# Logits evicted by VectorE with a running maximum, and a third threshold probe on ScalarE

**Profiler page.** The page is one execution under the profiler, slowest core; times in us unless marked ns, Lnnn a source line. Parts: engine busy times, 40 slices in busy tenths (PEclk is TensorE's granted clock), DMA queues, the critical chain, the costliest instruction groups (busy, mean ns, idle before and its releaser), DMA issues. The chain is left out here.

```text
span 2502.8 us, 33050 instructions
## 1 busy us (share of the span) xinstructions
PE 2015.0 (81%) x10174; PEld 1607.9 (64%) x10174; DVE 1567.8 (63%) x4792; ACT 1106.6 (44%) x1670; POOL 813.6 (33%) x2288
## 2 busy tenths in 40 slices
PE   5899994999999998689999999999971430407998
PEld 4677773777777786476677667766751320407997
DVE  3656568555566551587788778877889839502332
ACT  4333331333333323767767776777671100103443
POOL 0000000000000000467666766676674100072443
PEclk9999996999999999899999999999985765558999
DMA  3111110111111112112111211111100026036886
GB/s 103 56 60 60 60 47 22 51 60 60 60 60 60 60 60 73 55 44 64 60 55 46 64 60 55 46 64 58 43 7 3 9 64 214 13 114 179 208 215 147
DMA packets 72716, 177.47 MB, mean 71 GB/s; under 512 B 8160, under 2 KB 49568, under 8 KB 72224
## 3 DMA queue, kind: packets, MB, share of 16 engines
q1 hardware_dynamic: 61488, 160.25, 20.2%
q0 software_dynamic: 10992, 14.61, 3.0%
HBM read 148.02 MB, written 26.81 MB: 70 GB/s over the span
## 5 line engine op out<-in xcount | busy, mean ns | idle before, releaser
L558 ACT COPY L<-bank 128x512 f32<-128x512 f32 (+1 forms) x416 | 191.1, 516 | 373.5 <-PE bank L514 373.3
L497 PE MATMUL bank<-X,adj 128*128 128x257 f32 x1352 | 351.0, 389 | 0.0
L497 PE MATMUL bank<-Xf,adj 128*128 128x257 f32 x1352 | 350.9, 392 | 0.0
L567 ACT ACTIVATE AT<-bank 128x512 f32<-128x512 f32 (+1 forms) x364 | 196.6, 572 | 325.0 <-PE bank L453 323.9
L465 PE MATMUL bank<-Xa,AT 128*128 128x256 f32 x1352 | 324.7, 383 | 3.9 <-ACT AT L567 3.9
L465 PE MATMUL bank<-X,AT 128*128 128x256 f32 x1352 | 323.2, 380 | 0.0
L497 PEld LDWEIGHTS bank<-Xf,adj 128*128 128x128 f32 x1352 | 250.3, 192 | 93.3 <-issue 59.5
L497 PEld LDWEIGHTS bank<-X,adj 128*128 128x128 f32 x1352 | 247.8, 191 | 90.9 <-issue 57.1
L341 POOL MEMSET st<- 128x1 f32 x52 | 5.2, 99 | 917.9 <-ACT E L589 893.5
L465 PEld LDWEIGHTS bank<-Xa,AT 128*128 128x128 f32 x1352 | 249.3, 192 | 34.3 <-ACT AT L567 5.1
L465 PEld LDWEIGHTS bank<-X,AT 128*128 128x128 f32 x1352 | 247.1, 191 | 29.5
(11 more groups left out here) (363 smaller groups left out, 3560.7 us busy)
## 6 DMA issues: line engine op xcount, KB each, us to landing
adj<-in_adjT SPq DMA_DIRECT2D x104, 832.0 KB, 4.6
W1u<-in_W1e SPq DMA_DIRECT2D x59, 512.0 KB, 4.3
xgs<-xg SPq DMA_DIRECT2D x59, 129.0 KB, 2.9
h_dram<-hb SPq DMA_DIRECT2D x52, 128.0 KB, 4.6
W2e<-in_W2e SPq DMA_DIRECT2D x1, 4096.0 KB, 17.4
Xf<-in_x SPq DMA_DIRECT2D x1, 3328.0 KB, 12.4
hx<-h_dram SPq DMA_DIRECT2D x26, 128.0 KB, 4.5
xs<-h_dram SPq DMA_DIRECT2D x1, 3328.0 KB, 13.2
```

Source lines behind the costliest of these rows:

```text
L497: last = pe.matmul(psR[n % 2][:, 0:D + 1], adj[:, j // HALF, j % HALF, :], (X0 if n < T else Xf1)[:, j, :], start=(j == 0), stop=(j == T - 1))
L558: act.copy(L[:, :].rearrange("p (j s n) -> p j s n", s=2, n=P)[:, g0:g0 + n, side, :], psL[side][:, 0:n * P].rearrange("p (j n) -> p j n", ...
L567: act.activation(AT[:, n % NAT, 0:w, :], psT[n % 2][:, 0:w * P].rearrange("p (y n) -> p y n", y=w), ACT.Relu).then_inc(t_ev, 1)
```

**Old kernel.**

- time, median of 3 (lowest to highest): 2503.54 us (2500.76 to 2503.81)
- profiled execution, its span: 2504.8 us, 2502.8 us
- PE busy, whole span: 2015.0 us (81%)
- DVE busy: 1567.8 us (63%)
- ACT busy: 1106.6 us (44%)
- POOL busy: 813.6 us (33%)
- 1500 to 1700 us, in step 1: PE / DVE / ACT / POOL busy: 186.78 / 165.53 / 144.50 / 138.62 us
- granted TensorE clock in that stretch: 1.00
- starts of two successive L684 passes: 1500.06 and 1535.83 us

**Task.**

```python
for n in range(2):
    q = Xa @ W1.T @ W2.T;  k = Xa @ W3.T
    probs = softmax(q @ k.T)                      # N x N
    keep the largest entries of each row, until their sum reaches 0.9
    A = probs * mask / rowsum(probs * mask)
    Xf = R @ Xf                                   # R: normalised adjacency + I
    Xa = A @ Xa
    Z = Z + Xf @ U1[n].T + Xa @ U2[n].T
h = layernorm(X + Z)                              # then x + h, layernorm, 8 experts, top 2
```

**Patch.** In step 1 only. VectorE evicts the logits with a multiply by 1.0 and a maximum over each eviction in `accum_out`; a reduction over eight values gives the row's maximum, in place of the pass over L. ScalarE no longer evicts step 1's logits. The third probe, a pass of VectorE (L893), becomes a mass and a count pass of ScalarE. ScalarE's steep pass (the mask, M) moves ahead to group 5 of the transposed evictions, and the first two probes stand together behind them. GpSimd's aim for block k+2 moves ahead of the first halving for block k+3.

```diff
 # GpSimd
+                    pool.wait_ge(third, 2 * i + 2)
+                    link(pool.tensor_scalar(q(4), pr[:, p, 1:2], float(N), 0.5, ALU.add, ALU.mult))
+                    link(pool.tensor_scalar(tg[:, 1:2], q(4), t, pr[:, p, 0:1], ALU.mult, ALU.add))
-                    pool.wait_ge(lasted, i + 1)
-                    link(pool.tensor_copy(tg[:, 1:2], m3[:, p:p + 1]))
...
                     if there(k + 3):
                         begin(k + 3)
-                        halve(k + 3, 0)
                     if there(k + 2):
                         aim(k + 2)
+                    if there(k + 3):
+                        halve(k + 3, 0)
                     if there(k + 3):
                         halve(k + 3, 1)
 # ScalarE
                         if g == 1 and there(j):
                             queries(1, j)
+                        if g == 1 and there(k + 2):
+                            probe_mass(k + 2, 2)
                         if g == 2 and there(k - 1):
                             take_rows(1, k - 1)
+                        if g == 2 and there(k + 2):
+                            probe_count(k + 2, 2)
                         if g == 3 and there(k + 3):
                             exponentials(1, k + 3)
-                        if g == 5 and there(k + 3):
-                            probe_mass(k + 3, 0)
+                        if g == 5 and there(k + 1):
+                            steep(k + 1)
                     if there(k + 3):
-                        probe_count(k + 3, 0)
-                    if there(j):
-                        take_logits(1, j, 0)
-                    if there(k + 1):
-                        steep(k + 1)
-                    if there(j):
-                        take_logits(1, j, 1)
-                    if there(k + 3):
-                        probe_mass(k + 3, 1)
-                    if there(j):
-                        take_logits(1, j, 2)
-                    if there(k + 3):
-                        probe_count(k + 3, 1)
-                    if there(j):
-                        take_logits(1, j, 3)
+                        for x in range(2):
+                            probe_mass(k + 3, x)
+                            probe_count(k + 3, x)
 # VectorE
+                def take_logits(i, r):
+                    g0, n = SIDES[r]
+                    if r == 0:
+                        dve.wait_ge(e_ok, T + i)
+                    for side in range(2):
+                        x = 2 * r + side
+                        dve.wait_ge(lg_ps, (T + i) * NCH + x + 1)
+                        dve.tensor_scalar(L[:, :].rearrange("p (j s n) -> p j s n", s=2, n=P)[:, g0:g0 + n, side, :],
+                                          psL[side][:, 0:n * P].rearrange("p (j n) -> p j n", n=P), 1.0, None,
+                                          ALU.mult, ALU.max, accum_out=mxs[:, x:x + 1]).then_inc(lg_ev, 1)
+
+                def row_limit(i):
+                    p = i % 2
+                    dve.wait_ge(lg_ev, (T + i + 1) * NCH)
+                    link(dve.tensor_reduce(c(15), mxs[:, :], AX.X, ALU.max))
+                    dve.tensor_scalar(nm[:, p:p + 1], c(15), -1.0, LN16, ALU.mult, ALU.add).then_inc(cl_ok, 1)
...
-                            if there(k + 3):
-                                largest(1, k + 3)
                             if there(k + 1):
                                 select(1, k + 1)
+                                search(1, k + 1)
+                                keep(1, k + 1)
                             if there(k - 1):
                                 sums(1, k - 1)
-                            if there(k + 2):
-                                last_probe(k + 2)
-                            if there(k + 1):
-                                search(1, k + 1)
-                                keep(1, k + 1)
+                            if there(k + LEAD[1]):
+                                for x in range(len(SIDES)):
+                                    take_logits(k + LEAD[1], x)
+                                row_limit(k + LEAD[1])
```

More of the change, by code:

```diff
@@ L229, in build @@
         ones = sb("ones", [P, WIN])
+        mxs = sb("mxs", [P, NCH])
         nm = sb("nm", [P, 2])
@@ L258, in build @@
         ntb = sb("ntb", [P, 2])
-        m3 = sb("m3", [P, 2])
         pr = sb("pr", [P, 2, 2])
@@ L263, in build @@
         spill = x0_flat[:, NP:2 * NP].bitcast(mybir.dt.bfloat16)
-        dump, dump_v = spill[:, 0:N], spill[:, NP:2 * NP]
+        dump = spill[:, 0:N]
         def e_of(s, i):
@@ L272, in build @@
         (adj_used, qw_ok, lg_ps, lg_ev, cl_ok, ce_ok, e_ok, a_ok, t_ps, t_ev, at_used, xr_ok, xa_ok, xt_ps, xt_ok,
-         z_ps, k_ok, h_ok, h_out, ch, pch, probe_ok, probed, last_ok, lasted, b_ok, g_ok, v_ok, m_ok) = (
+         z_ps, k_ok, h_ok, h_out, ch, pch, probe_ok, first, second, third, last_ok, b_ok, g_ok, v_ok, m_ok, probe_ok2) = (
             sem(f"{name}_g") for name in (
                 "adj_used", "qw_ok", "lg_ps", "lg_ev", "cl_ok", "ce_ok", "e_ok", "a_ok", "t_ps", "t_ev", "at_used", "xr_ok",
-                "xa_ok", "xt_ps", "xt_ok", "z_ps", "k_ok", "h_ok", "h_out", "ch", "pch", "probe_ok", "probed", "last_ok",
-                "lasted", "b_ok", "g_ok", "v_ok", "m_ok"))
+                "xa_ok", "xt_ps", "xt_ok", "z_ps", "k_ok", "h_ok", "h_out", "ch", "pch", "probe_ok", "first", "second", "third", "last_ok",
+                "b_ok", "g_ok", "v_ok", "m_ok", "probe_ok2"))
+        passes = (first, second, third)
         adj_in = [sem(f"adj_in{h}") for h in range(2)]
@@ L389, in halve @@
                     link(pool.tensor_scalar(q(6), q(7), -0.5, tg[:, 0:1], ALU.mult, ALU.add))
-                    pool.wait_ge(probed, 4 * i + 2 * r + 2)
+                    pool.wait_ge(passes[r], 2 * i + 2)
                     link(pool.tensor_scalar(q(4), pr[:, p, 1:2], float(N), 0.5, ALU.add, ALU.mult))
@@ L395, in halve @@
                     pool.tensor_scalar(ntb[:, p:p + 1], t, -1.0, None,
-                                       ALU.mult).then_inc(probe_ok if r < HALVINGS - 2 else last_ok, 1)
+                                       ALU.mult).then_inc(probe_ok2 if r < HALVINGS - 2 else last_ok, 1)
                     narrow(i)
@@ L596, in probe_mass @@
                         act.wait_ge(e_ok, T + i + 1)
-                    act.wait_ge(probe_ok, 2 * i + r + 1)
-                    reach(act, probed, 4 * i + 2 * r)
+                        act.wait_ge(probe_ok, i + 1)
+                        reach(act, second, 2 * i)
+                        reach(act, third, 2 * (i - 2) + 2)
+                    elif r == 1:
+                        act.wait_ge(probe_ok2, i + 1)
+                        act.wait_ge(first, 2 * i + 2)
+                    else:
+                        act.wait_ge(last_ok, i + 1)
+                        act.wait_ge(second, 2 * i + 2)
                     act.activation(dump, e_of(1, i)[:, 0:N], ACT.Relu, bias=ntb[:, p:p + 1],
-                                   accum_out=pr[:, p, 0:1]).then_inc(probed, 1)
+                                   accum_out=pr[:, p, 0:1]).then_inc(passes[r], 1)
                 def probe_count(i, r):
                     p = i % 2
-                    act.wait_ge(probed, 4 * i + 2 * r + 1)
+                    act.wait_ge(passes[r], 2 * i + 1)
                     act.activation(dump, e_of(1, i)[:, 0:N], ACT.Sign, bias=ntb[:, p:p + 1],
-                                   accum_out=pr[:, p, 1:2]).then_inc(probed, 1)
+                                   accum_out=pr[:, p, 1:2]).then_inc(passes[r], 1)
                 def steep(i):
@@ L671, in _, with largest @@
                 c = lambda k: sm[:, k:k + 1]
-                def largest(s, i):
+                def largest(i):
                     p = i % 2
                     fresh()
[L677 to L684, removed]
+                    dve.wait_ge(lg_ev, (i + 1) * NCH)
+                    for t in range(NP // CW):
+                        last = dve.max(CL[:, p, t * G8:(t + 1) * G8], L[:, t * CW:min((t + 1) * CW, N)])
+                    link(last)
+                    link(dve.tensor_reduce(c(15), CL[:, p, :], AX.X, ALU.max))
+                    dve.tensor_scalar(nm[:, p:p + 1], c(15), -1.0, LN16, ALU.mult, ALU.add).then_inc(cl_ok, 1)
[13 more added lines that the diff above has]
+                    link(dve.tensor_reduce(c(15), mxs[:, :], AX.X, ALU.max))
                     dve.tensor_scalar(nm[:, p:p + 1], c(15), -1.0, LN16, ALU.mult, ALU.add).then_inc(cl_ok, 1)
@@ L887, in sums @@
                     dve.tensor_tensor(hb[:, p, :], psM[:, 0:D], prev, ALU.add).then_inc(h_ok, 1)
[L889 to L894, removed]
                 dve.memset(ones[:, :], 1.0)
@@ L909, in _ @@
                             if there(k + 1):
-                                largest(0, k + 1)
+                                largest(k + 1)
                                 select(0, k + 1)
```

**Forecast.** A serial chain of ScalarE and GpSimd in step 1 was taken to bound the kernel at 36.0 us a block. Over 22 full blocks +5 us, filling +7, the end -5 gave 2509 us, range 2475 to 2545.

**Outcome.** New time over old: 1.010, so slower.

| | before | after |
|---|---|---|
| median | 2502.23 us (2500.76 to 2503.81, 4 runs) | 2527.64 us (2525.64 to 2529.82, 4 runs) |
| ratio | 1 | 1.010, 95% interval 1.0085 to 1.0115 |
| span of the profiled execution | 2502.8 us | 2523.9 us |
| exponential of step 1's block 0 starts at | 985.96 us | 979.80 us |
| exponential of block 4 starts at | 1113.97 us | 1114.37 us |

The last row is the span less the row of block 23. Up to block 4 the two kernels come out even (0.4 us), but by two parts that cancel: block 0's exponential comes 6.2 us earlier, and from it to block 4's the change takes 134.6 us instead of 128.0. The steady blocks cost 33.6 us, the end gave back 12.9 us; together 21.1 us, the difference of the spans.

What follows compares the result with a forecast made beforehand.

Steps and rivals of the forecast that it cites:

- TensorE's old waits go, a new one comes: Step 1, TensorE: its 2.5 us a block of waiting is freed but returns as a wait for its turned bank.
- the order and the length of the chain at full clock: Step 1, ScalarE and GpSimd: second probe starts about 15.9 us after the exponential; once round takes 36.0 us a block.
- The direction: Whole kernel: slower by over 0.2% at chance 0.42, within 0.2% at 0.22, faster by over 0.2% at 0.36.
- ScalarE's row copy: Step 1, ScalarE: counted from the end of the count, the row copy comes at 6.6 us, after the third probe.
- one small GpSimd operation is held behind keep: Step 1, GpSimd's aim: 3.6 us of its 10.1 us is one small operation held up; keep's pass still falls into it.
- The fill and the end: Outside the steady blocks: filling the pipeline costs some 7 us more, its end gains perhaps 5 us.
- the case that no operation of the aim was held: Step 1, GpSimd's aim: chain shortens by 2.7 us, TensorE binds at 33.2 us a block, 2449 us in all.
- TensorE's floor: Step 1, TensorE: about 33.2 us a block, the 35.8 us spacing of blocks less 2.5 us of idle time.

**Why the forecast had the direction and not the size.**

**The main cause, stated outright.** The change makes step 1's threshold search one serial loop of ScalarE and GpSimd: exponential, begin (GpSimd sets up the block's bracket), all of the aim for the block before (GpSimd computes where the selection looks), first halving (GpSimd's next guess), second probe, second halving, third probe, exponential again. Each turn of it also leaves TensorE a rest of 3.1 us with a low clock behind it, and that makes the loop itself longer. The loop takes 37.55 us a block where TensorE had set 35.78 us. Two runs show what it is made of. With the aim cut in two, so that its second half no longer lies ahead of the second probe, the changed kernel took 2478.92 us instead of 2527.64 us (ratios to before 0.990 and 1.010), a block 35.39 us, and the clock stayed at 1.00. With useless matmuls in TensorE's wait the changed kernel took 2502.85 us (ratio 0.9995), a block 36.12 us.

**Right: TensorE's old waits go, a new one comes.** The forecast said that the 2.5 us a block that TensorE waited, for the logits banks and for the first turned bank (a PSUM bank with a transposed piece of the block), would come back as a wait for the turned bank. The waits for the logits banks vanished, and the wait for the first turned bank grew from 1.0 to 3.1 us.

**Right: the order and the length of the chain at full clock.** Forecast were 15.9 us from the exponential's end to the second probe (16.3 measured) and 36.0 us round the loop. With TensorE's clock kept up the loop measured 36.12 us.

**The direction was in part luck.** The forecast of 2509 us had the kernel 0.2% slower, without a low clock. In the run in which the clock stayed up by useless matmuls, a block was 0.3 us longer than before, much as forecast, and the whole kernel was no slower than before (ratio 0.9995, interval 0.9985 to 1.0005). So the 1.0% that makes the result clearly slower came from a term that the forecast did not have.

**Wrong in size: that ScalarE's row copy (of the finished rows, transposed by TensorE) comes 6.6 us after its last count pass.** That term of the loop's sum was taken from the kernel before, where TensorE rests 1.02 us and runs on at a granted clock of 1.00. In the changed kernel TensorE rests 3.14 us for the first turned bank, the next 3.90 us run at 0.56, and the first product takes 3.30 us instead of 1.89. The copy waited 1.34 us for TensorE and came at 8.2 us, and the exponential behind it in ScalarE's fixed order was as late; with the clock kept up it came at 6.5 us without a wait. The low clock costs 1.43 us a block (37.55 - 36.12), 27 us over 19 blocks; the forecast had 0.2 us a block for everything and the trace shows 1.77. The Trainium skill, "TensorE: Matmul & The Clock Gate", Part 1, says that the array runs at 1.2 GHz when it has been idle and at 2.4 GHz when busy; the granted clock of 0.56 behind the rest agrees with that, and the product's 3.30 us instead of 1.89 too. What the forecast missed is that TensorE, off the loop at full speed, comes onto it by its first product at the low clock.

**Right: one small GpSimd operation is held behind keep.** Keep is VectorE's pass that applies the mask. The operation, in the aim, took 3.63 us from 1534.60 us, inside VectorE's pass of 3.69 us that began at 1534.38. With the aim cut in two the same happened behind a second pass of VectorE, the first of the selection (3.72 us instead of 0.39). The Trainium skill, "SBUF — State Buffer", section "SBUF: two separate sides", states the mechanism: VectorE and GpSimd share one pair of ports, and a VectorE operation with two inputs in SBUF holds it for its whole length against a GpSimd operation that reads SBUF. The rows agree. The evictions, from PSUM with one input, held nobody: GpSimd's operations beside them took 0.1 to 0.6 us each.

**The fill and the end.** Forecast were 7 us more for filling the pipeline and 5 us less at its end. From block 0's exponential to block 4's the change did take 6.6 us more, but block 0's came 6.2 us earlier, which the forecast did not have: in the trace before, it waits for VectorE's 3.6 us pass for the maximum behind the last eviction, and that pass is gone. The end was 12.9 us shorter, more than twice the forecast. VectorE is the busiest engine there (142.94 of 166 us before), and it lost its probe and its maximum. That these are the reasons was read from the traces and not tried.

**Two small slips in the forecast's sums.** Its terms (5, 7 and -5 us on 2503.5 us) give 2510 us and not 2509. For the case that no operation of the aim was held, it took 2.7 us off the loop; the rows (3.60 us held, 0.29 us for the like operation next to it) give 3.3 us. Neither changes the argument, since TensorE was to set the pace in that case.

**The parts of the change.** With VectorE's evictions alone the kernel took 2506.79 us (ratio 1.001): VectorE, still with its own probe to make and then kept waiting for ScalarE's mask, ended keep 1.5 us after TensorE had begun to wait for a logits bank; TensorE rested 2.05 to 2.20 us, and the clock fell behind 11 of 19 such rests. With the third probe alone on ScalarE it took 2550.6 us (ratio 1.019): ScalarE was busy 32.1 us of a block of 37.25 and waited for guesses and logits in the rest. In the whole change keep ended at 1538.1 us, before TensorE began the first logits at 1539.5 us. GpSimd's old order within the change was worse (2556.6 us, ratio 1.021): it took 3.5 us from the second probe's wait and put 4.7 us on the third's.

**What stays open.** With the aim cut in two there was no low clock left to cure; what was left was ScalarE's wait of 3.84 us for the third guess, while a VectorE pass held GpSimd. A kernel in which no VectorE pass holds GpSimd was not tried, and that it would reach TensorE's floor is only argued. That floor is nearer 32.6 us a block, TensorE's busy time in a block of that run, than the 33.2 us of the forecast.

**What to carry to other kernels.**

When work is moved off the busiest engine, follow the new order of each engine once round the loop and add up the semaphores' chain, hold-ups included: here engines busy 28% and 47% of the span set the time. If the sum leaves TensorE a wait of two or three microseconds in every round, price its next product at the low clock (here after every rest of 3.1 us, and after 11 of 19 of 2.05 to 2.20 us), and ask whether that product lies on the loop. Cutting a long helper sequence at the point where its results are no longer urgent cost nothing here and was worth 2%.

**What the hardware showed that I had not expected.**

- TensorE's clock fell after short rests between long busy stretches. Rests of 1.02 and 1.72 us were followed by a granted clock of 1.00; of 19 rests of 2.05 to 2.20 us in one kernel 11 were followed by a lower clock (0.73 over 4.28 us behind one of 2.20 us) and 8 by 1.00, with no order by their length; 3.14 us by 0.56 over 3.90 us; 4.22 us by 0.50 over 3.85 us; 5.40 us by 0.51 over 5.92 us.
- Four useless matmuls a block, 3.6 us of TensorE, made a kernel faster by 1.0%.
- 2.1 us more on the loop cost 3.4 us a block (37.55 to 40.9 us), as a longer rest (5.40 us instead of 3.14) was followed by a longer stretch at the low clock.
- VectorE's eviction of 128 x 512 with its running maximum took 0.69 us and 0.08 us for the read of the sum, against ScalarE's plain copy of 0.5 to 0.6 us, so the maximum came all but free.
